# Moving the head of a retention layer into the last walk of an attention layer

## The edit

The head of the retention moves from the retention's block into the attention's.

- The tensors `w_hi`, `w_lo`, `h_hi`, `h_lo`, the moments and ln1 are allocated outside both blocks and used by both: the attention's split weights and context parts lie where the retention's lie later. `x_res` and `z` are allocated first, and hold the bias, shift and sum tables of the attention until these are done with.
- SP loads ln1 at the start; batches 0 to 3 of the residual at step 118, the key weights at step 130, batches 4 to 6 at step 133. The last batch's residual is written by DVE into `x_res` directly: its store, the wait for it and the two reloads go.
- DVE takes moments of batches 0 to 3 at steps 122 to 125, of 4 to 6 at 138 to 140; ACT splits the key weights at 132 to 135, DVE at 133 to 136.
- After the walk: root, scales and normalising for batches 0 to 6, then for batch 7 by itself; transposes through five banks instead of two, behind the last output product.
- The retention's block begins with the key projections; it loads Wq and Wv at once, the others as before.

The core of the diff:

```diff
@@ SP, in the walk
+                    if t == BIAS_FREE:                                   # 118
+                        sp.wait_ge(biased, HG * G * B)
+                        sp.wait_ge(x_stored, 16 * (1 + B // 2))
+                        sp.dma_start(x_res[:, 0:B // 2], ...).then_inc(res_in[0], 16)
+                    if t == TOTAL_FREE:                                  # 130
+                        sp.wait_ge(total_mm, G * (B - 1))
+                        sp.dma_start(rk_raw, env["Wk"]...).then_inc(rk_in, 16)
+                    if t == SHIFT0_FREE:                                 # 133
+                        sp.wait_ge(shifted, HG * (LAST_U + G))
+                        sp.wait_ge(x_stored, 16 * B)
+                        sp.dma_start(x_res[:, B // 2:B - 1], ...).then_inc(res_in[1], 16)
-                sp.wait_ge(x_done, B)
-                sp.dma_start(env["x_dram"][B - 1], x_row[:]).then_inc(x_stored, 16)
-                sp.wait_ge(x_stored, 16 * (B + 1))
@@ ACT
+                    if 0 <= t - RK_STEP < DC:                            # 132 to 135
+                        act.wait_ge(rk_in, 16)
+                        act.activation(w_hi[:, 0, t - RK_STEP, :], rk_raw[:, t - RK_STEP, :], ACT.Copy)
+                root(slice(0, B - 1), 0)
+                for b in range(B - 1):
+                    high_h(b)
+                root(slice(B - 1, B), 1)
+                high_h(B - 1)
@@ DVE
+                def moment(b):
+                    dve.wait_ge(res_in[b // (B // 2)], 16)    # b < 7; x_done for b = 7
+                    dve.bn_stats(stats[:, b, :], x_res[:, b, :]).then_inc(moments, 1)
+                    dve.wait_ge(moments, MOMENT_AT[b])
+                    dve.bn_aggr(r_mv[:, b, :], stats[:, b, :]).then_inc(moments, 1)
+                    if 0 <= t - MOMENT_STEP < B // 2:                    # 122 to 125
+                        moment(t - MOMENT_STEP)
+                    if 0 <= t - RK_STEP - 1 < DC:                        # 133 to 136
+                        dve.wait_ge(w_hi_done, 2 * DC + c + 1)
+                        dve.tensor_tensor(w_lo[:, 0, c, :], rk_raw[:, c, :], w_hi[:, 0, c, :], subtract)
+                    if B // 2 <= t - MOMENT_STEP2 < B - 1:               # 138 to 140
+                        moment(t - MOMENT_STEP2)
+                scales(slice(0, B - 1), 0)
                 dve.wait_ge(o_mm, B * C * G)
                 dve.wait_ge(wo_mm, B - 1)
                 dve.reciprocal(aT[:], ...)
                 divide(B - 1)
+                scales_end(slice(0, B - 1), 0)
+                for b in range(B - 1):
+                    normalise(b)
+                low_h(0)
+                low_h(1)
                 residual(B - 1)
+                moment(B - 1)
+                low_h(2)
+                scales(slice(B - 1, B), 1)
+                low_h(3)
+                low_h(4)
+                low_h(5)
+                low_h(6)
+                scales_end(slice(B - 1, B), 1)
+                normalise(B - 1)
+                low_h(B - 1)
@@ PE
+                def turn_h(b):
+                    pe.wait_ge(normed, B + b + 1)
+                    if b < RING_BANKS:
+                        pe.wait_ge(shifted, HG * LAST_T)
+                    else:
+                        pe.wait_ge(h_lo_done, b - RING_BANKS + 1)
+                    for c in range(DC):
+                        mm = pe.transpose(ring[b % RING_BANKS][:, c * T:(c + 1) * T], normal[:, b, c * P:(c + 1) * P], ident[:])
+                    mm.then_inc(turned, 1)
                 output(B - 1)
+                for b in range(B):
+                    turn_h(b)
@@ retention_phase: the same steps are taken out of SP, ACT, DVE and PE
                 for i, (name, src) in enumerate(WEIGHTS):
-                    if i >= 2:
-                        sp.wait_ge(w_lo_done, (i - 1) * DC)
+                    if i == 0:
+                        continue
+                    if i >= 3:
+                        sp.wait_ge(w_lo_done, (i - 2) * DC)
```

More of the change, by code:

```diff
@@ L343, in keep_shift, with root, high_h @@
                                    ).then_inc(shift_out, 1)
+                def root(part, first):
+                    act.wait_ge(moments, MOMENTS_DONE[first])
+                    act.activation(r_small[:, 0, part], r_mv[:, part, 1], ACT.Sqrt, bias=r_eps[:, 0:1]).then_inc(std_done, 1)
+                    act.wait_ge(moments, MOMENTS_DONE[first] + 3)
+                    act.activation(r_small[:, 3, part], r_small[:, 2, part], ACT.Sqrt, bias=r_eps[:, 1:2]
+                                   ).then_inc(std_done, 1)
+                def high_h(b):
+                    act.wait_ge(turned, B + b + 1)
+                    for c in range(DC):
+                        cp = act.activation(h_hi[:, c, b, :], ring[b % RING_BANKS][:, c * T:(c + 1) * T], ACT.Copy,
+                                            scale=ln1[:, c:c + 1])
+                    cp.then_inc(h_hi_done, 1)
                 high_weights(0)
@@ new lines, in scales @@
+                def scales(part, first):
+                    n = MOMENTS_DONE[first]
+                    dve.wait_ge(std_done, 2 * first + 2)
+                    dve.reciprocal(r_small[:, 1, part], r_small[:, 0, part]).then_inc(moments, 1)
+                    dve.wait_ge(moments, n + 1)
+                    dve.tensor_tensor(r_small[:, 4, part], r_small[:, 1, part], r_small[:, 1, part], ALU.mult
+                                      ).then_inc(moments, 1)
+                    dve.wait_ge(moments, n + 2)
+                    dve.tensor_tensor(r_small[:, 2, part], r_small[:, 4, part], r_mv[:, part, 1], ALU.mult
+                                      ).then_inc(moments, 1)
@@ new lines, in scales_end @@
+                def scales_end(part, first):
+                    n = MOMENTS_DONE[first]
+                    dve.wait_ge(std_done, 2 * first + 3)
+                    dve.reciprocal(r_small[:, 5, part], r_small[:, 3, part]).then_inc(moments, 1)
+                    dve.wait_ge(moments, n + 4)
+                    dve.tensor_tensor(r_small[:, 6, part], r_small[:, 1, part], r_small[:, 5, part], ALU.mult
+                                      ).then_inc(moments, 1)
+                    dve.wait_ge(moments, n + 5)
@@ new lines, in normalise, with low_h @@
+                def normalise(b):
+                    dve.tensor_scalar(normal[:, b, :], x_res[:, b, :], r_mv[:, b, 0:1], r_small[:, 6, b:b + 1],
+                                      ALU.subtract, ALU.mult).then_inc(normed, 1)
+                def low_h(b):
+                    dve.wait_ge(h_hi_done, b + 1)
+                    for c in range(DC):
+                        lo = dve.scalar_tensor_tensor(out=h_lo[:, c, b, :], in0=ring[b % RING_BANKS][:, c * T:(c + 1) * T],
+                                                      scalar=ln1[:, c:c + 1], in1=h_hi[:, c, b, :].bitcast(F32),
+                                                      op0=ALU.mult, op1=ALU.subtract)
+                    lo.then_inc(h_lo_done, 1)
@@ L773, in weights @@
                                        ).then_inc(w_hi_done, 1)
[L775 to L786, removed]
                 weights("rq")
-                act.wait_ge(v_step, 8)
+                act.wait_ge(v_step, 1)
                 act.activation(gtmp[:, 2, :], gtmp[:, 1, :], ACT.Exp, scale=-1.0).then_inc(a_step, 1)
-                act.wait_ge(a_step, 3)
+                act.wait_ge(a_step, 1)
                 act.activation(gtmp[:, 3, :], gtmp[:, 2, :], ACT.Ln, bias=1.0).then_inc(a_step, 1)
-                act.wait_ge(v_step, 10)
+                act.wait_ge(v_step, 3)
                 act.activation(decay[:], decay[:], ACT.Exp).then_inc(a_step, 1)
```

146 lines of the change are left out of this document (68 added, 78 removed).

## What the kernel has to compute

```python
x = x + _L0_xattn_ref(_layernorm(x), ctx_1024, wq, wk, wv, wo, rel_bias)
x = x + _L0_attn_ref(_layernorm(x), ln1_w, ln2_w, Wq, Wk, Wv, Wg, Wo, ...)
x = x + _L0_ffn_ref(_layernorm(x), w_router, ...)
# cross attention, 8 batches of 128 rows against 2048 context rows, 16 heads of 32
weights = softmax(q @ k.T + bias); attn = (weights @ v) @ wo
# head of _L0_attn_ref
h = x * rsqrt(mean(x * x) + 1e-6) * ln1_w      # x is already layer-normalised
q, k, v = h @ Wq.T, h @ Wk.T, h @ Wv.T
```

## The kernel as it stood

| what | value |
|---|---|
| median of 3 runs | 2026.01 us (2022.97 to 2026.1) |
| the profiled execution, its own time | 2024.19 us |
| its span | 2022.4 us |
| PE busy | 1879.8 us, 93% |
| DVE / ACT / POOL busy | 56% / 38% / 40% |
| mean granted PE clock, share of full | 0.963 |
| HBM read / written | 184.80 / 14.70 MB |

### One profiled run, no edit

How to read it: one execution, slowest core, us unless ns; L and a number is a source line. 1 busy time by engine, 2 the same in 40 slices (tenths; PEclk the granted TensorE clock), 3 DMA queues, 4 the chain that set the end, 5 groups by cost and what they waited for, 6 DMA issues and landing times. The chain is left out here.

```text
span 2022.4 us, 40991 instructions
## 1 busy us (share of the span) xinstructions
PE 1879.8 (93%) x17262; PEld 1441.6 (71%) x17262; DVE 1130.8 (56%) x2156; ACT 778.0 (38%) x1292; POOL 805.9 (40%) x641
## 2 busy tenths in 40 slices
PE   7999999999999999999999999399779997599995
PEld 6777777777777777777777777277567876499995
DVE  4537556556557557557557557555755233355553
ACT  3224434443443443443444435231244220366663
POOL 2117676676676676676676760000000000100001
PEclk9999999999999999999999999699889996799998
DMA  6122122122122122122122101310040005799993
GB/s 205 58 84 74 34 74 74 42 70 74 44 68 74 48 64 78 47 61 79 47 60 74 54 1 34 104 52 1 1 148 25 1 1 214 274 365 360 361 358 109
DMA packets 107945, 201.96 MB, mean 100 GB/s; under 512 B 8977, under 2 KB 46161, under 8 KB 102657
## 3 DMA queue, kind: packets, MB, share of 16 engines
q1 hardware_dynamic: 106304, 195.13, 28.8%
q0 software_dynamic: 1472, 4.40, 0.7%
HBM read 184.80 MB, written 14.70 MB: 99 GB/s over the span
## 5 line engine op out<-in xcount | busy, mean ns | idle before, releaser
L278 POOL TENSOR_TENSOR total<-total,probT 128x512 f32<-128x512 f32 x392 | 503.5, 1284 | 231.6 <-ACT probT L326 207.4
L407 DVE TENSOR_REDUCE negm<-bank 128x1 f32<-128x512 f32 x512 | 327.0, 686 | 181.5 <-PE bank L532 177.1
L388 DVE TENSOR_TENSOR probT<-bank,shift 128x512 f32<-128x512 f32 (+1 forms) x512 | 291.6, 616 | 215.4 <-PE bank L544 215.4
L326 ACT ACTIVATE probT<-probT 128x1024 f32<-128x1024 f32 x256 | 271.2, 1059 | 227.1 <-DVE probT L388 214.2
L320 ACT ACTIVATE v<-bank 128x512 f32<-128x512 f32 x128 | 76.4, 597 | 474.0 <-PE bank L507 474.0
L254 POOL TENSOR_TENSOR ctx_lo<-ctx_raw,ctx_hi 128x512 fp32r<-128x512 f32 x124 | 160.8, 1296 | 171.8 <-ACT ctx_hi L303 167.8
L562 PEld LDWEIGHTS bank<-probT,v 128*32 128x32 f32 x4096 | 104.0, 109 | 94.0 <-ACT probT L326 92.0
L507 PE MATMUL bank<-ctx_hi,wkv_hi 128*128 128x512 f32 x512 | 152.8, 420 | 11.3 <-ACT ctx_hi L303 11.3
L544 PEld LDWEIGHTS bank<-q,k 32*128 32x128 f32 x4096 | 126.0, 186 | 46.1 <-issue 44.1
L1330 POOL MEMSET zero_sb<- 128x512 f32 x1 | 0.5, 525 | 393.3 <-POOLq L1100 393.3
L507 PE MATMUL bank<-wkv_hi,ctx_hi 128*128 128x512 f32 x512 | 152.3, 419 | 0.0
(11 more groups left out here) (240 smaller groups left out, 2797.2 us busy)
## 6 DMA issues: line engine op xcount, KB each, us to landing
w_sb<-w SPq DMA_DIRECT2D x10, 4096.0 KB, 14.0
w_sb<-w SPq DMA_DIRECT2D x40, 1024.0 KB, 6.3
ctx_raw<-ctxT SPq DMA_DIRECT2D x124, 256.0 KB, 3.2
bias<-bias_table SPq DMA_DIRECT2D x32, 512.0 KB, 5.0
shift<-bias_table SPq DMA_DIRECT2D x32, 512.0 KB, 5.0
slots<-zero_sb SPq DMA_DIRECT2D x17, 256.0 KB, 3.1
down_w<-down SPq DMA_DIRECT2D x11, 256.0 KB, 2.7
xslot<-slots SPq DMA_DIRECT2D x11, 256.0 KB, 9.1
```

What stands on the lines that cost most here:

```text
L278: pool.tensor_tensor(total[:, g], total[:, g], part, ALU.add).then_inc(add_step, 1)
L326: act.activation(pT[:, u % 2, j:j + 2], pT[:, u % 2, j:j + 2], ACT.Exp).then_inc(exp_done, 1)
L388: dve.tensor_tensor(pT[:, u % 2, j, i0:], sc[:, i0:], shift[:, g, j].unsqueeze(1).broadcast_to([P, ST - i0, T]), ALU.add).then_inc(shifted, 1)
L407: dve.tensor_reduce(negm[:, c, h:h + 1], sc[:], AX.X, ALU.max, negate=True).then_inc(max_done, 1)
```

## Expected

Bound: PE, busy 93%, but at the join a serial chain left it only transposes for 34.91 us. Gain 16.2 - 1.0 - 0.2 - 0.2 = 14.8 us, giving 2009.4 or 2011.2; predicted 2010, range 2004.5 to 2018.

## On the chip

| | before | after |
|---|---|---|
| median of 4 runs, us | 2026.03 (2022.97 to 2026.1) | 2012.35 (2009.83 to 2014.59) |
| the profiled execution's own time (span) | 2024.19 (2022.4) | 2014.59 (2012.8) |
| PE busy, mean granted clock | 1879.8 us, 0.963 | 1881.8 us, 0.966 |
| HBM read / written, MB | 184.80 / 14.70 | 184.54 / 14.44 |

A forecast was written before the change was run, and what follows sets the result against it.

The forecast's parts named there:

- The chain: From the last output product's end to the first key projection: 18.5 us forecast in place of 34.91.
- the second root: Batch 7's square root behind the output product: DVE was to idle about 2 us for it.
- The insertions: Moments, subtractions and copies in the last walk's gaps: covered, 0.2 us in all; 9.7 with no cover; half or more uncovered 8%.
- What ln1 cost: At the start, a 2 KB load ahead of the second context block: 0.2 us, between 0 and 0.64.
- the first root: On ACT behind the walk's last exponent, delaying the reciprocal: 0.2 us, between 0 and 0.7.
- The query weights: Asked for at the new block's start: land 5.2 us later, hidden with 0.9 in hand; cover failing there 8%.
- POOL's constants: Six small loads in the new block: there at about 1315.2, before the decays ask at 1316.0; cover failing there 8%.
- the halt at the decays: PE's wait in the key projections: stays at 1.64 us and is the only one there.
- the low slice: Slice of the profile page where PE's share falls to 3 tenths, at the join; read as 26.
- If the weight load slowed the shift load beside it: Key-weight load at step 130, behind the last shift load: up to 5 us, taken as 0.
- DVE or ACT waiting for a DMA: Inside the walk: named as a sign that the forecast was wrong; no size given.
- the clock at the block's start: First key projection begins at half clock: 1.85 us, between 0.85 and 2.5; 1.0 lost against before.

The follow-up runs named there:

- e2: Changed kernel with full loads, its inserted ACT copies, DVE subtractions and statistics of steps 132 to 140 cut to 32 of 512 columns; 2064.47 us (routing changed too).
- e4: Changed kernel with batch 7's residual, moment, roots and normalising put ahead of most low parts; 2005.68 us, ratio 0.9907.
- e6: Changed kernel with unused identity transposes on PE, 72 behind batch 6's and 22 behind batch 7's; 2009.14 us, ratio 0.9925.
- e1: Changed kernel with the key-weight load and second residual load cut to 32 of 512 columns, every instruction kept; 2061.28 us (routing changed too).
- e3: Changed kernel with key weights loaded in four pieces behind the shift tables, the second residual load in three, their users later; 2009.22 us, ratio 0.9924.
- e5: Changed kernel with the key weights still one 1 MB load, but issued at step 132 behind the last shift table, split two steps later; 2010.85 us, ratio 0.9929.
- e7: Changed kernel with key weights and residual loaded in pieces and batch 7's statistics put early, together; 2002.29 us, ratio 0.9883.
- e8: Changed kernel with split loads, early batch 7, query weights loaded early in four pieces and 36 unused transposes behind batch 7's; 2003.16 us, ratio 0.9887.

## Looking back

### Why the prediction was right, step by step

**Right.** The chain, forecast at 18.5, took 17.4 (forecasts in brackets): 0.47 to the first high part (0.65), high parts 7.33 (7.65), root and operations 0.68 (1.01), low parts 4.22 (4.32), scales and normalising 0.90 (1.04), batch 7 at half clock 3.46 (3.48), block end 0.33 (0.35). DVE idled 1.65 for the second root (about 2). The insertions cost nothing to speak of: with the loads small the whole walk is 0.19 late (0.2 forecast), and between the stands the steps keep their pace. What ln1 cost (0.2) can't be told: the matmul that stood at 20.04 starts 0.45 later in the changed kernel's trace, but from 0.13 earlier to 0.74 later over the nine kernels that load ln1 so. From the exponents' end to the reciprocal it is 2.19 (1278.93 to 1281.12) for 2.13 before, so the first root cost 0.06 (0.2). The table load starts 0.02 behind the last exponent and its function follows at once (1278.95 + 1.28, then 1280.24), without the drain of the Trainium skill's page (ScalarE: Activation LUTs, "What ACT_TABLE_LOAD costs"): the row decides again. The query weights landed in 5.6 (5.2) and stayed hidden, POOL's constants too, and the halt at the decays (1.55, forecast 1.64) is the only one in the key projections. One reading was off, the number of the low slice (25, not 26); nothing was worked out from it.

**Failed: "If the weight load slowed the shift load beside it, that would cost up to 5 us; I take 0, since both are in one queue, in that order."** The key weights and the residual's second load cost the walk 5.0 us in the profiled execution (5.54 at the reciprocal less the 0.52 that was there), and by another way than the one weighed. I had asked who queues behind the load and who waits for its data, and not what else the DMA engines carry: PE's own instructions (last section). About 3.3 of the 5.0 are the two stands and what came with them (2.58 less 0.52, and 1.26), 1.7 the clock behind the first. Counted the same way, the walk lost 3.8, 2.8 and 3.2 in e2, e4 and e6, where the loads lie as in the changed kernel, and 0.1 to 0.6 in e1, e3, e5, e7 and e8, where they are small or later. The second stand has the residual's load beside it; no run moved that load alone. By the medians of e3 against the changed kernel and of e7 against e4 the loads' place is worth 3.1 and 3.4 (1.2 and 4.1 by the gains over the kernel before beside each), hardly more than medians can tell; the trace is the firmer ground. It was named as a sign of a wrong forecast only in the form "DVE or ACT waiting for a DMA"; it was PE, and no wait was shown.

**Mis-sized: the clock at the block's start.** Taken was 1.85 (0.85 to 2.5) for the half clock, so 1.0 lost at the third key copy; all twelve matmuls ran at half (2.04, 1.91, 1.91), it ended 11.78 after the first projection's start, and 1.75 were lost against the 10.03 of before. In e6, at full clock, it ended 9.66 after.

**Why the sum came out near.** At the first projection 16.2 were forecast, 13.1 measured: 17.5 from the chain and 1.1 from an output product with more of it at full clock (5.40 for 6.52), less 5.5 at the reciprocal. At the sixth projection 11.4 are left, at the end 9.6. The last 1.8 go in stretches that the change doesn't touch. From the sixth projection to the span's end it is 684.8 before and 686.6 after, and 681.9 to 687.2 in e3 to e7, so 1.8 is within what this stretch varies by; what makes it vary, no run tested. The profiled execution of after is 2.2 above its median and that of before 1.8 below (2026.03): 9.60 + 2.24 + 1.84 = 13.7, the gain of the medians. So much of the nearness is luck: the trace alone gives 9.6 for 14.8, as a chain and a product each 1.1 shorter than forecast stand against 5.0 in the walk and 1.8 behind the join that were not seen; the other 4.1 of the 13.7 come from which executions were profiled.

### What to carry to other kernels

Before a large load is moved into a dense stretch, look at what else uses the DMA engines there, instruction loads included, and try it a few steps later or in pieces: the same bytes then cost 0.4 to 0.6 us in the walk in place of 2.8 to 5.0. In a batched handover let the last batch's statistics go first and its bulk work last: this order alone took 5.8 us off the join (e4). After each saving read the next wait before spending work on the one after: in e8 two cured waits gave 0.5 us, because the decays stood behind them and the cure itself held the block back by 0.9.

### What the runs showed of the hardware

**Instruction loads share the DMA engines.** The DMA view lists a queue "instruction" beside the data's. In after, over 1225 to 1232 (packets, MB, share of the engines):

```profile
q1 hardware_dynamic: 617, 1.12, 48.0%
q8 instruction: 1, 0.02, 0.9%
```

The view does not name the engine that q8 is for, but its packets keep step with PE: from the first to the last, one packet of 16 KB goes out for every 256.0 records that the trace has of PE (matmuls, weight loads and the few that are not counted as busy), in before and in after alike. DVE, next in number, has 2471 records in all in after, for 129 packets. By its own record the packet ahead of the first stand lies as follows:

| kernel | packet starts | PE records from there to the place of the stand | key weights then | stand, ended at |
|---|---|---|---|---|
| before | 1224.48 | 183 | none | none |
| e1 / e3 / e5 | 1225.01 / 1225.64 / 1225.10 | 155 / 161 / 163 | 32 columns / later / later | none |
| e7 / e8 | 1224.80 / 1225.10 | 155 / 157 | later | none |
| e4 / e6 | 1227.49 / 1227.19 | 35 / 35 | 1 MB | 1.60, 1229.86 / 1.58, 1229.50 |
| after / e2 | 1227.88 / 1228.10 | 19 / 19 | 1 MB | 1.77, 1230.21 / 1.88, 1230.56 |

Counted from PE's scores before it (1220.83 in before, 1221.35 in after), the packet starts after 3.7 to 4.1 us without the 1 MB and after 6.3 to 6.5 with it, and PE goes on 2.3 to 2.5 us after that start. The second stand is of the same kind: its packet starts at 1247.62 in after, and PE goes on 2.33 later. In all four kernels with stands PE halts before the same two matmuls of its list, 767 records apart, three packets' worth. The Trainium skill (Runtime: NRT & Kernel Launch, "Instruction fetch mechanics") says that each engine's sequencer fetches its instructions ahead in 16 KiB blocks by a DMA queue of its own, and that the cost is mostly hidden. The packets of 16 KB agree, and hidden it is before and in e1, e3, e5, e7 and e8; behind a full burst it is not.

**The clock after a rest.** Unused transposes held full clock over PE's rest (first projection 1.17 for 2.04), while in e8 a halt of 1.80 us was followed by half clock and in e7 one of 1.07 was not. The length of a halt alone does not decide it: e2's stand of 1.88 was followed by a product at full clock (3.70). One execution each: a sign, not a rule.
